# Attention2 of an eight-block transformer on one Trainium2 chip: the low parts of the second half's key and value weights on GpSimd in place of VectorE

## The chip, the cores and the metric

The kernel runs on the eight cores of one Trainium2 chip, all with the same program. Each core computes 64 of the 512 output rows: four cores share one batch, and each holds the whole sequence of its batch, rotated so that its own 64 rows come first. There is no exchange between cores. The metric is the device time in microseconds of the slowest core.

## The reference

The reference chains eight blocks over `x` (2 x 256 x 512) with a context `ctx_4096` (2 x 512 x 512): four attentions and four feed-forward blocks, each on a layer norm and added to `x`. The change lies in the fifth, called attention2 here:

```
kv = concatenate([context, latents], axis=1)          # 768 rows of 512
q = (latents @ Wq) -> 32 heads of 128
k = (kv @ Wk) -> 8 heads of 128
v = (kv @ Wv) -> 8 heads of 128
q, k = rms_norm(q, q_norm_w), rms_norm(k, k_norm_w)
probs = softmax(q . k / sqrt(128))                    # 4 query heads to a key head
out = (probs @ v) -> 4096 columns
return out @ Wo
```

`Wk` and `Wv` are 512 x 1024 each. Everything is float32, and the output is compared with a float32 result.

## The kernel before

**Products in three terms.** TensorE multiplies in a rounded format (fp32r). To come near float32, most operands are held as two parts: `hi` is the value rounded to that format by a ScalarE copy, and `lo` is the value minus `hi`. A product is three matmuls (`mm3`, L756 to L758): hi x hi, lo x hi and hi x lo. So each weight matrix that comes from memory as `raw_X` is split into `w_X_hi` and `w_X_lo` before TensorE can use it.

**Slots and steps.** Weights come in loads of 128 x 2048 elements (1 MB) into slots A, B, C and others. The order of the work is written out by hand: a function for each block returns a list of steps, and each of the five engines walks the same list and does what a step asks of it. A load is `("W", load)`, issued by SP; its split is `("HI", load, i, n)` on ScalarE (L1226) and `("LO", load, i, n)` on VectorE (L1500) or GpSimd (L1699), for piece i of n. Semaphores count the pieces. `piece` (L120) divides the columns of a piece between GpSimd (the first `share` of them) and VectorE (the rest); the share comes from the table POOL_SHARE (L85), which gives GpSimd all of `w_o4` (the output weights of attention2) and of `w_xk` (the keys of a later block), and nothing of others. `lo_parts` (L129) says how many engines take part, so how far `lo_` is counted up.

**Attention2** (`attention2_steps`, L350). There are eight key heads, worked in two halves of four. Half 0 uses loads ("C", "w_k4", 0) and ("A", "w_v4", 0), which the block before has split. Half 1 uses ("C", "w_k4", 1) and ("C", "w_v4", 1), which share slot C one after the other:

- The keys of half 1 are loaded at the start of the block. Their split in two pieces of 128 x 1024 stands behind the value tile `("V", CT, 0)`. Behind it stand the load of the values of half 1, the last value tile of half 0, the load of the queries of head 2 into raw_Q, the query norms QN, two score tiles S with their maxima and exponentials (X) and the scaling of the probabilities by 1/sum (R, on GpSimd, L1746), and then `("KN", 0, 1)`, TensorE's first matmuls with the keys of half 1.
- The values of half 1 are split at head g = 2 (`second`, L392), behind R of the units 6 and 7 and the transposition of the keys of head 4, and ahead of the split of the output weights of head 2 (`b`) and of the queries of head 4 (QT). `("V", 0, 1)`, the first value tile of half 1, follows in `fill(2)`.

TensorE waits in `weights(slot)` (L801) until all low parts of the slot are counted. SP waits for the same count before it loads the slot again, and SP's loads are issued in the order of the steps, so whatever follows such a load waits with it. On GpSimd a `LO` step waits for its rounded piece, then subtracts; the steps R, `LO` and the norm's power run in the order of the list. VectorE's other steps here take the low parts of tiles from PSUM (L1356, L1493, L1510), the maxima (L1524, L1529) and the reciprocals (L1534).

The lines that decide which engine makes a low part:

```
POOL_SHARE = {"w_gu": 0, "w_dn": 0, "w_k2": 0, "w_o4": 1, "w_xk": 1}
    share = POOL_SHARE.get(array_of(load), 0)
    return i * size, i * size + int(size * share), i * size + size
```

Of the kernel before, what the change touches and what calls it, by code (L numbers as in the profile page):

```python
# [84 lines left out]
POOL_SHARE = {"w_gu": 0, "w_dn": 0, "w_k2": 0, "w_o4": 1, "w_xk": 1}  # L85


FIRST = ("A", "w_gu", 0)


WARMING = {"x0": 18, "x1": 3, "sums": 1, "layer1": 0, "layer3": 8, "xT6": 12, "ct": 5, "xT7": 12, "rt": 8}
# [19 lines left out]
def array_of(load):  # L111
    return load[1]


def width_of(load):

    return {"w_dn": D, "w_gu": SLOT // 2}.get(array_of(load), SLOT)


def piece(step):  # L120

    _, load, i, n = step
    size = width_of(load) // n

    share = POOL_SHARE.get(array_of(load), 0)
    return i * size, i * size + int(size * share), i * size + size


def lo_parts(step):  # L129

    lo, mid, hi = piece(step)
    return int(mid > lo) + int(mid < hi)
# [103 lines left out]
def followed(block, jobs):  # L236

    out = []
    for tt in range(tiles_of(block)):
        out += [*jobs[tt], ("bn", block, tt)]  # L240
    return out + [("xn", block, tt) for tt in range(tiles_of(block))]
# [6 lines left out]
def start_steps():  # L248
    return [("start",), *followed(0, [[]] * TT), ("scale",), *[("xqT", tt) for tt in range(TT)], ("quantise",),
            ("fetch",), ("W", ("C", "w_k2", 0)), ("W", FIRST), ("sums",), *followed(1, [[("qmm", tt)] for tt in range(TT)]),  # L250
            ("W", ("dn0", "w_dn", 0)), ("W", ("B", "w_gu", 1)), ("HI", FIRST, 0, 1), ("Kp",)]

# [189 lines left out]
def build_program(nc, ins, out, blocks=8):  # L442
    ctx = ExitStack()
    with ctx:
# [736 lines left out]
        def _(act):  # L1181
# [3 lines left out]
            def do(step, block):  # L1185
# [29 lines left out]
                elif k == "HI":  # L1215
                    _, load, i, n = step
                    slot, (at, _, end) = slot_of(load), piece(step)

                    if c.any("g_full"):
# [120 lines left out]
        def _(dve):  # L1340
# [21 lines left out]
            def do(step, block):  # L1362
# [125 lines left out]
                elif k == "KT":  # L1488
                    for half in range(2):
# [4 lines left out]
                            .then_inc(sem("t_done"), 1)  # L1494
                elif k == "LO":
                    slot, (_, at, end) = slot_of(step[1]), piece(step)
                    if at < end:

# [343 lines left out]
```

## Time and profile before

| What | Value |
|---|---|
| Runs, median (lowest to highest) | 686.85 us (685.74 to 687.5), 3 runs |
| The profiled execution's own time | 688.99 us |
| Its span, slowest core (core 2) | 687.2 us |
| Spans of the eight cores | 680.4 to 687.2 us |
| Mean granted TensorE clock, cores 0 to 3 / 4 to 7 (median) | 0.982 / 0.991 |
| Busy: TensorE / VectorE / ScalarE / GpSimd | 664.8 / 448.5 / 341.2 / 120.4 us |

The span runs from the first to the last instruction of a core; the execution's time holds a little more than the span. Busy time counts what an engine computes, without waits. PE is the matmuls of TensorE and PEld its weight loads, DVE is VectorE, ACT ScalarE, POOL GpSimd, and SPq the queue of SyncE that issues the DMAs. "<-" in brackets behind a row names what ended the idle time before it.

### The profile page before, as it was taken

How to read it: one execution, taken by the hardware profiler on the slowest of the kernel's cores; microseconds unless marked ns; L12 is line 12 of the kernel's file. 1: busy time of each engine (PE TensorE's matmuls, PEld its weight loads, DVE VectorE, ACT ScalarE, POOL GpSimd, SP SyncE). 2: the span in 40 equal slices, each digit the busy share in tenths (PEclk: the TensorE clock that was granted, in tenths of full speed). 3: DMA queues.
4: the chain of work that ended last, by engine and by line, in shares of the span. 5: the costliest groups of instructions: out<-in, count | busy, mean ns of one | idle time of the engine just before them, and what ended most of it. 6: DMA issues, size and time to landing. Idle time of an engine off the chain costs nothing.

```text
span 687.2 us, 10204 instructions; the slowest of 8 cores (680.4 to 687.2 us)
## 1 busy us (share of the span) xinstructions
PE 664.8 (97%) x3845; PEld 560.4 (82%) x3846; DVE 448.5 (65%) x830; ACT 341.2 (50%) x746; POOL 120.4 (18%) x122
## 2 busy tenths in 40 slices
PE   6899999999999999999999999999999999999996
PEld 2699788888888988898887788878888889868863
DVE  6777747777776677668685667625455338968533
ACT  3556527666665566556564234435766347511101
POOL 1100011222221222112121000000242235600000
PEclk9899999999999999999999989899999999999899
DMA  8456501211111111111103245412333537576900
GB/s 242 143 184 199 199 1 52 72 62 62 62 62 62 62 62 62 62 61 63 61 1 123 92 154 185 136 48 101 146 122 124 181 127 239 200 268 234 271 31 8
DMA packets 15632, 79.49 MB, mean 116 GB/s; under 512 B 2336, under 2 KB 2592, under 8 KB 8544
## 3 DMA queue, kind: packets, MB, share of 16 engines
q1 hardware_dynamic: 15584, 78.84, 34.0%
q8 instruction: 31, 0.51, 0.3%
q14 instruction: 17, 0.14, 0.1%
HBM read 78.70 MB, written 0.13 MB: 115 GB/s over the span
## 4 chain that ended last, share of the span: by engine, by line
PE 78%; DVE 12%; issue 5%; ACT 3%; DMA 1%; POOL 0%; POOLq 0%; ACTq 0%; SPq 0%; DVEq 0%
PE banks L756 17%; PE banks L758 17%; PE banks L757 17%; PE banks L1007 7%; PE banks L774 6%; PE banks L1096 3%; PE banks L963 3%; PE banks L778 3%; DVE w_A_lo L1500 2%; PE banks L1105 2%; PE banks L1038 1%; ACT w_A_hi L1226 1%; DVE w_B_lo L1500 1%; DVE PT_lo L1356 1%; ACT w_B_hi L1226 1%
## 5 line engine op out<-in xcount | busy, mean ns | idle before, releaser
L1746 POOL TENSOR_SCALAR prob<-prob,rinv 128x768 f32<-128x768 f32 x80 | 73.7, 923 | 338.4 <-DVE rinv L1534 338.4
L1311 ACT ACTIVATE PT_hi<-banks 128x384 fp32r<-128x384 f32 x160 | 70.0, 490 | 50.4 <-PE banks L1007 49.9
L1356 DVE TENSOR_TENSOR PT_lo<-banks,PT_hi 128x384 fp32r<-128x384 f32 x160 | 81.1, 548 | 0.9 <-ACT PT_hi L1311 0.8
L1007 PE MATMUL banks<-ident,prob 128*128 128x128 f32 x480 | 66.2, 274 | 2.3 <-DVE PT_lo L1356 1.6
L1522 DVE TENSOR_REDUCE nbias<-banks 128x1 f32<-128x768 f32 x64 | 60.0, 939 | 0.0
L1304 ACT ACTIVATE prob<-banks,nbias 128x768 f32<-128x768 f32 x64 | 58.0, 907 | 4.0 <-DVE nbias L1522 3.3
L1007 PEld LDWEIGHTS banks<-ident,prob 128*128 128x128 f32 x480 | 54.0, 140 | 5.6 <-POOL prob L1746 2.6
L756 PE MATMUL banks<-KX_hi,QX_hi 128*128 128x512 f32 (+1 forms) x160 | 55.6, 348 | 0.0
L757 PE MATMUL banks<-KX_lo,QX_hi 128*128 128x512 f32 (+1 forms) x160 | 54.0, 337 | 0.0
L758 PE MATMUL banks<-KX_hi,QX_lo 128*128 128x512 f32 (+1 forms) x160 | 54.0, 337 | 0.0
L756 PE MATMUL banks<-PT_hi,VX_hi 128*128 128x512 f32 (+1 forms) x144 | 53.0, 368 | 0.0
L758 PE MATMUL banks<-PT_hi,VX_lo 128*128 128x512 f32 (+1 forms) x144 | 51.2, 355 | 0.0
L757 PE MATMUL banks<-PT_lo,VX_hi 128*128 128x512 f32 (+1 forms) x144 | 51.0, 354 | 0.0
L1226 ACT ACTIVATE w_B_hi<-raw_B 128x512 fp32r<-128x512 f32 (+2 forms) x58 | 47.6, 836 | 3.7 <-PE banks L758 3.7
L756 PE MATMUL banks<-H_hi,w_A_hi 128*128 128x256 f32 x168 | 48.4, 288 | 0.1
L758 PE MATMUL banks<-H_hi,w_A_lo 128*128 128x256 f32 x168 | 47.3, 281 | 0.0
L757 PE MATMUL banks<-H_lo,w_A_hi 128*128 128x256 f32 x168 | 47.1, 280 | 0.0
L1727 POOL TENSOR_TENSOR rstd<-var,neg_half 128x1 f32<-128x1 f32 x13 | 8.3, 640 | 208.2 <-DVE var L1391 208.2
L1500 DVE TENSOR_TENSOR w_A_lo<-raw_A,w_A_hi 128x512 fp32r<-128x512 f32 (+2 forms) x46 | 39.8, 872 | 4.7 <-ACT w_A_hi L1226 4.7
L1226 ACT ACTIVATE w_A_hi<-raw_A 128x512 fp32r<-128x512 f32 (+2 forms) x47 | 36.4, 783 | 12.5 <-PE banks L778 7.4
L1500 DVE TENSOR_TENSOR w_B_lo<-raw_B,w_B_hi 128x512 fp32r<-128x512 f32 (+2 forms) x46 | 39.8, 871 | 4.2 <-ACT w_B_hi L1226 4.1
L1356 DVE TENSOR_TENSOR OX_lo<-banks,OX_hi 128x512 fp32r<-128x512 f32 x16 | 11.1, 692 | 42.6 <-ACT OX_hi L1316 42.6
(292 smaller groups left out, 1621.7 us busy)
## 6 DMA issues: line engine op xcount, KB each, us to landing
raw_B<-in_w_o SPq DMA_DIRECT2D x15, 1024.0 KB, 5.4
raw_A<-in_w_q SPq DMA_DIRECT2D x12, 1024.0 KB, 5.3
scale<-in_scale_w SPq DMA_DIRECT2D x6, 1024.0 KB, 9.0
raw_A<-in_w_ex SPq DMA_DIRECT2D x4, 1024.0 KB, 5.2
raw_B<-in_w_ex SPq DMA_DIRECT2D x4, 1024.0 KB, 5.2
raw_C<-in_w_k SPq DMA_DIRECT2D x3, 1024.0 KB, 6.5
raw_A<-in_w_gu SPq DMA_DIRECT2D x6, 512.0 KB, 3.6
raw_Q<-in_w_q SPq DMA_DIRECT2D x3, 1024.0 KB, 9.6
```

Source lines behind the costliest of these rows:

```text
L756: nc.tensor.matmul(o, a[0], b[0], start=start, stop=False)
L757: nc.tensor.matmul(o, a[0], b[1], start=False, stop=False)
L758: return nc.tensor.matmul(o, a[1], b[0], start=False, stop=stop)
L774: nc.tensor.matmul(o, a[p], b[q], start=i + j == 0, stop=False)
L1007: m = nc.tensor.transpose(t[:, m_ * P:m_ * P + P], probs(block, u)[:, kk:kk + P], ident[:, :])
L1226: copy(w[slot][0][:, at:end], raw[slot][:, at:end], ACT.Copy).then_inc(sem("hi_" + slot), 1)
L1304: copy(probs(block, u)[:, :], S[u % 2], ACT.Exp, bias=nbias[:, u % 4:u % 4 + 1], scale=scale, accum_out=rsum[:, u % 4:u % 4 + 1]).then_inc ...
L1311: copy(turned_probs(block, u, 0, half), src, ACT.Copy).then_inc(sem("hi"), 1)
L1356: tt_(dst, src, f32(hi_), ALU.subtract).then_inc(sem(done), 1)
L1500: tt_(w[slot][1][:, at:end], raw[slot][:, at:end], f32(w[slot][0][:, at:end]), ALU.subtract)\
L1522: nc.vector.reduce_max(nbias[:, u % 4:u % 4 + 1], S[u % 2], AX.X, negate=True).then_inc(sem("bias"), 1)
L1746: nc.gpsimd.tensor_scalar(p[:, :], p[:, :], rinv[:, u % 4:u % 4 + 1], 1.0, ALU.mult, ALU.mult)\
```

## The change

Two loads are named in SECOND, the key and the value weights of half 1 of attention2. For them `piece` returns a share of 1 for GpSimd. The `LO` steps of these loads, four in all, are thus walked by GpSimd (L1699 before) and skipped by VectorE (L1500). The list of steps, the rounding, the loads and the counts stay. A name that stands in POOL_SHARE is not affected.

```
--- before.py
+++ after.py
@@ -86,6 +86,7 @@
 FIRST = ("A", "w_gu", 0)
+SECOND = (("C", "w_k4", 1), ("C", "w_v4", 1))
@@ -122,7 +123,7 @@
     _, load, i, n = step
     size = width_of(load) // n
-    share = POOL_SHARE.get(array_of(load), 0)
+    share = POOL_SHARE.get(array_of(load), 1 if load in SECOND else 0)
     return i * size, i * size + int(size * share), i * size + size
```

## Rows read from the trace of the kernel before

**Rows 1.** The page: busy time of each engine, and the chain by engine.

```profile
PE 664.8 (97%) x3845; PEld 560.4 (82%) x3846; DVE 448.5 (65%) x830; ACT 341.2 (50%) x746; POOL 120.4 (18%) x122
...
PE 78%; DVE 12%; issue 5%; ACT 3%; DMA 1%; POOL 0%; POOLq 0%; ACTq 0%; SPq 0%; DVEq 0%
```

**Rows 2.** Windows, core 2: stretch, length, PE PEld DVE ACT POOL busy, PEclk, DMA, GB/s.

```profile
479.00:530.00 51.00, 50.85 (x338) 45.23 (x337) 26.03 (x58) 34.62 (x115) 15.70 (x11) 1.00 0.40 145
...
541.00:605.00 64.00, 63.10 (x417) 56.03 (x416) 45.40 (x81) 34.35 (x71) 28.70 (x16) 1.00 0.64 214
```

**Rows 3.** Groups by form: count, busy us, mean ns of one, idle before.

```profile
L1500 DVE TENSOR_TENSOR w_C_lo<-raw_C,w_C_hi 128x1024 fp32r<-128x1024 f32 x4 | 4.7, 1225 | 0.3 <-ACT w_C_hi L1226 0.3
...
L1699 POOL TENSOR_TENSOR w_C_lo<-raw_C,w_C_hi 128x1024 fp32r<-128x1024 f32 x2 | 4.8, 2392 | 0.0
```

**Rows 4.** Timeline, place 1 (keys): start us, length us, engine, line, operation.

```profile
473.17 2.00 ACT L1226 ACTIVATE w_C_hi<-raw_C 128x1024 fp32r<-128x1024 f32 x2
...
474.25 2.36 DVE L1500 TENSOR_TENSOR w_C_lo<-raw_C,w_C_hi 128x1024 fp32r<-128x1024 f32 x2 [0.25 <-ACT w_C_hi L1226]
476.53 0.68 DVE L1356 TENSOR_TENSOR VX_lo<-banks,VX_hi 128x512 fp32r<-128x512 f32 x1
...
477.84 0.39 PE L756 MATMUL banks<-w_C_hi,H_hi 128*128 128x512 f32 x1
...
477.01 0.43 SPq L712 DMA_DIRECT2D raw_Q<-in_w_q  x1
...
492.93 3.68 PE L963 MATMUL banks<-XO,raw_Q 128*128 128x64 f32 x32
```

**Rows 5.** Timeline, place 2 (values), TensorE, ScalarE, VectorE, GpSimd and SP.

```profile
528.50 3.68 PE L963 MATMUL banks<-XO,raw_Q 128*128 128x64 f32 x32
...
529.14 1.80 POOL L1746 TENSOR_SCALAR prob<-prob,rinv 128x768 f32<-128x768 f32 x2 [11.30 <-DVE rinv L1534]
...
529.67 2.00 ACT L1226 ACTIVATE w_C_hi<-raw_C 128x1024 fp32r<-128x1024 f32 x2
...
530.76 2.38 DVE L1500 TENSOR_TENSOR w_C_lo<-raw_C,w_C_hi 128x1024 fp32r<-128x1024 f32 x2
...
532.70 5.01 POOL L1699 TENSOR_TENSOR w_B_lo<-raw_B,w_B_hi 128x1024 fp32r<-128x1024 f32 x2 [1.77 <-ACT w_B_hi L1226]
...
533.19 0.80 PE L756 MATMUL banks<-w_C_hi,H_hi 128*128 128x512 f32 x1 [1.00 <-DVE w_C_lo L1500]
...
537.78 0.33 SPq L712 DMA_DIRECT2D raw_B<-in_w_o  x1
...
552.84 2.01 ACT L1226 ACTIVATE w_B_hi<-raw_B 128x1024 fp32r<-128x1024 f32 x2
```

**Rows 6.** Timeline: two pairs of low parts on GpSimd, and VectorE beside the second.

```profile
496.76 4.75 POOL L1699 TENSOR_TENSOR w_B_lo<-raw_B,w_B_hi 128x1024 fp32r<-128x1024 f32 x2
...
574.60 5.63 POOL L1699 TENSOR_TENSOR w_B_lo<-raw_B,w_B_hi 128x1024 fp32r<-128x1024 f32 x2
...
574.36 3.62 DVE L1623 TENSOR_SCALAR raw_R<-pk 128x1024 int32<-128x1024 int32 x2
```

**Rows 7.** DMA issues by line: count, KB of one, median us from issue to landing.

```profile
raw_B<-in_w_o SPq DMA_DIRECT2D x15, 1024.0 KB, 5.4
...
raw_Q<-in_w_q SPq DMA_DIRECT2D x3, 1024.0 KB, 9.6
```

**Rows 8.** Windows for the clock: first two cores 2 and 1, the rest core 2.

```profile
527.00:541.00 14.00, 13.00 (x70) 11.10 (x69) 6.04 (x11) 7.42 (x12) 6.81 (x4) 0.88 0.06 16
...
527.00:541.00 14.00, 13.01 (x78) 11.23 (x77) 6.04 (x10) 7.42 (x13) 6.83 (x4) 1.00 0.26 89
...
533.00:536.00 3.00, 2.81 (x7) 2.25 (x8) 0.56 (x2) 1.11 (x3) 3.00 (x2) 0.50 0.00 0
...
24.00:32.00 8.00, 6.87 (x35) 6.90 (x36) 4.50 (x7) 5.39 (x11) 0.00 (x0) 0.57 0.53 138
...
620.00:650.00 30.00, 29.50 (x213) 26.72 (x212) 24.12 (x38) 3.89 (x6) 0.55 (x1) 0.91 0.82 250
```

More of the change, by code:

```diff
@@ L88 @@
 FIRST = ("A", "w_gu", 0)
+SECOND = (("C", "w_k4", 1), ("C", "w_v4", 1))
 WARMING = {"x0": 18, "x1": 3, "sums": 1, "layer1": 0, "layer3": 8, "xT6": 12, "ct": 5, "xT7": 12, "rt": 8}
@@ L123, in piece @@
     size = width_of(load) // n
-    share = POOL_SHARE.get(array_of(load), 0)
+    share = POOL_SHARE.get(array_of(load), 1 if load in SECOND else 0)
     return i * size, i * size + int(size * share), i * size + size
```

## The prediction

> **What bounds the kernel now.** I read the page first: TensorE is busy for 97% of the span of 687.2 us and 78% of the chain that ended last is its own work, against 12% for VectorE [rows 1]. So an edit on VectorE or GpSimd costs or brings time only where TensorE waits for the edited piece. The windows show that there is little slack to absorb a delay: between 479 and 530 us TensorE is busy for 50.85 of 51 us, between 541 and 605 for 63.10 of 64 [rows 2]. A matmul that starts late there shifts all that follow. Next I asked for the moved pieces: four VectorE subtractions of 128x1024, 1225 ns each, while the same subtraction with the same shape on GpSimd, which the cross keys use already, takes 2392 ns [rows 3]. Last I read the two places in order of time. They differ.
>
> Place 1 is the key weights [rows 4]. ScalarE rounds the halves from 473.17, VectorE starts the first low part at 474.25, and TensorE's first matmul of the second half's keys starts at 477.84 without having waited: the low parts were done at about 476.6, when VectorE went on to the next value tile (476.53; records overlap by some 0.1 us). The slack is about 1.2 us.
>
> Place 2 is the value weights [rows 5]. TensorE ends its queries at 528.50 + 3.68 = 532.18 and then waits 1.00 us for VectorE's second low part, which ends at 530.76 + 2.38 = 533.14; it starts at 533.19. So the moved work stands on the path already, with 0.05 us from its end to the matmul.
>
> **The change, part by part.** SECOND makes `piece` give the whole of these two loads to GpSimd. VectorE skips four instructions (L1500), GpSimd gets four (L1699). Counts on `lo_C` stay, as one piece per step is still added; ScalarE's rounding, all DMAs and the order of the steps stay.
>
> The price of a pair on GpSimd is 4.75 us where it runs undisturbed, as at 496.76, against 5.63 us at 574.60, where VectorE's nibble shifts run beside it [rows 6]. I take 4.75, because in both new stretches VectorE has only instructions with a PSUM source, or of one column, beside it; 5.63 is the upper end.
>
> Place 1: GpSimd is idle (its first job after the weights is the probabilities, which need the scores) and can start as VectorE did, at 474.25. It ends at 474.25 + 4.75 = 479.00, the matmul follows at 479.05 in place of 477.84: **+1.2 us**. With 5.63 it would be +2.1. Nothing gives this back: VectorE's value tile now comes some 0.4 us earlier, but its consumer is far behind in TensorE's queue. Behind GpSimd's pair stands the scaling of the first probabilities, not needed before TensorE has done the keys and the next queries. Behind SP's wait on `lo_C` stand the load of the value weights and that of raw_Q, issued at 477.01 and then at about 479.4; its reader is the matmul at 492.93, 15.9 us later, against a landing of 9.6 us for such a load [rows 7]. 2.4 us late it still lands some 5 us early, counting TensorE's own shift. Cost nothing.
>
> Place 2: GpSimd must first scale two tiles of probabilities, until 529.14 + 1.80 = 530.94; the first half of the weights is rounded half way through ScalarE's 2.00 us from 529.67, a little earlier. So it starts at 530.94, ends at 530.94 + 4.75 = 535.69, and the matmul starts at 535.74 in place of 533.19: **+2.55 us** (+3.4 with 5.63). TensorE's wait grows from 1.0 to 3.55 us. Behind the pair on GpSimd stand the low parts of the output weights, which ran from 532.70 for 5.01 us; they now run from 535.69 to about 540.4, 2.7 us later. SP waits for these before it loads raw_B again (537.78, now about 540.5); ScalarE reads that load at 552.84, and such a load lands in 5.4 us [rows 7], so 6 us or more are left. The loads queued behind it on SP have readers later still. Cost nothing. The 2.4 us freed on VectorE bring nothing: its next piece waits for ScalarE, and the chain at this place ran through the low parts alone.
>
> The clock is the term with no clean row. After the present wait of 1.0 us core 2 runs at 0.50 of full speed, the 1.2 GHz level, from 533 to 536 [rows 8]. In 527 to 541 us cores 0, 2 and 6 show a mean of 0.88 and the five others 1.00 (a row of each kind stands); 0.12 x 14 us is 1.7 us lost, so 3.4 us at half speed. Core 2 issues 70 matmuls there and core 1 78, which at 0.23 us each (the spacing at full speed) is 1.6 to 1.8 us; I take 1.6. So the slowest core pays for one low stretch already. With a wait of 3.55 us I expect it on all cores, which adds nothing on core 2 unless it lasts longer. Lower end: the low stretch falls into the idle time and nothing is paid, -1.6. Upper end: near 24 us there is a low stretch twice as long (a mean of 0.57 over 8 us, 3.4 us lost, so 6.8 us at half speed) [rows 8]; 3.4 less the 1.6 already paid is +1.8. I take **+0.4**, nearer to the stretch seen at this very place. At place 1 I take none: TensorE does dense 512-column work on both sides of a wait of only 1.2 us.
> By the Trainium skill ("TensorE: Matmul & The Clock Gate", part 1 and the section on HAM oscillation) idle gaps take the array to half its clock and sustained work is needed to bring it back. By that rule every core would pay at place 2, where three of eight do now; the slowest core would pay what it pays today or more, and the sum would stay at 3.75 or above.
>
> Sum: 1.2 + 2.55 + 0.4 = **+4.15 us**. The profiled execution took 688.99 us, 1.8 us more than its span, and would come to 693.1. It stands 2.1 us above the median of the runs, 686.85; the difference carries over, and 686.85 + 4.15 = **691.0 us**.
>
> **The rivals.** About 0.3% (2.06 us) is what a measurement of this kernel can tell from no change.
> - Contention on the memory side: each pair takes 5.63 instead of 4.75 us, 0.9 more at each place, 692.8. For it, the row at 574.60; against it, VectorE runs no instruction of that kind in the new stretches. Chance 0.07.
> The Trainium skill ("SBUF — State Buffer", Who interferes with whom) has VectorE and GpSimd exclude one another only if VectorE uses two ports or two SBUF inputs; by it this rival would be nil and the sum would keep 4.75 for a pair. The row at 574.60 shows the two running beside one another, each longer, so I keep its price as a bound.
> - The low clock lasts twice as long, 3.75 + 1.8 = 5.55, so 692.4. For it, the longer wait. Chance 0.12.
> - The low clock falls into the wait: 3.75 - 1.6 = 2.15, so 689.0. Chance 0.10.
> - Place 1 costs nothing, since GpSimd starts earlier or a later wait takes the shift up: 691.0 - 1.2 = 689.8. Against it, 0.15 us of idle time in the 51 us behind [rows 2]. Chance 0.06.
> - Not slower: the later stretch of reduced clock goes. Between 620 and 650 us the mean granted clock is 0.91 [rows 8], 0.09 x 30 = 2.7 us lost. It falls to 0.81 while all cores work densely; if the new pauses keep it away, the net is 4.15 - 2.7 = +1.4, 688.3, within the bound. It decides from 2.1 us given back. Against it, 90 us of dense work lie between. Chance 0.04.
> - The load is not matched and VectorE goes on: 686.85. The tuples in SECOND are those of the steps, so 0.01.
>
> **How the numbers follow.** The forecast has the remaining 0.60. The range goes from the hidden low clock (689.0, and 0.1 for the spread of runs) to contention and a long low stretch in part together, 693.2: 688.9 to 693.2. Slower by over 0.3% (above 688.9): the forecast, the first two rivals, the fourth, half of the third, less a little for what I can't see: 0.90. Same 0.08, faster 0.02; for faster GpSimd would have to finish its pair within 1.24 us of 530.94, before TensorE is free at 532.18, and a single half takes 2.39.
>
> **What would show it.** Right: four w_C_lo instructions more on GpSimd of about 2.38 us, none on VectorE in this stage; a new wait of some 1.2 us of TensorE for GpSimd before the second half's first keys; the wait before its first values at some 3.6 us in place of 1.0; a low clock behind it on all or nearly all cores; equal spacing of everything between and behind. Wrong: no wait at place 1, pairs far from 4.75 us, a new wait for a load, or a total that differs from the two waits by more than the clock explains.

## The result, and the profile after

The change costs time: 694.9 us, median of 5 runs, against 686.85 us of 5 runs of the kernel before beside it. In some executions of either kernel the cores of one die run at a lower clock and take longer, in two of the five here (714.57 and 723.89 us); the ratios of this document leave them out. The ratio is 1.0111, with an interval of 1.0092 to 1.0130; on 686.85 that is +7.6 us (+6.3 to +8.9). Forecast were +4.15 us and 691.0, with 693.2 as the upper end. The direction was forecast right, the size was not.

The profiled execution took 694.69 us (before 688.99). The page of after, the heading, the chain by engine and the busy times:

```profile
span 692.9 us, 10205 instructions; the slowest of 8 cores (686.2 to 692.9 us)
...
PE 77%; DVE 12%; issue 5%; ACT 3%; POOL 2%; DMA 1%; POOLq 0%; ACTq 0%; SPq 0%; DVEq 0%
...
PE 666.4 (96%) x3846; PEld 560.3 (81%) x3846; DVE 443.7 (64%) x826; ACT 340.7 (49%) x746; POOL 129.1 (19%) x126
```

Against [rows 1] VectorE has four instructions less, GpSimd is 8.7 us busier, and GpSimd's share of the chain went from 0 to 2%. The group of w_C_lo on GpSimd has grown from two instructions to six; its three numbers are the shortest, median and longest in ns, then come the starts of the first and the last in us:

```profile
L1700 POOL TENSOR_TENSOR w_C_lo<-raw_C,w_C_hi x6: 2344/2384/2397, 473.0 to 599.0; 128x1024 fp32r<-128x1024 f32 x6
```

Timeline of after, core 1 (the slowest), place 1, the counterpart of [rows 4]:

```profile
473.03 4.73 POOL L1700 TENSOR_TENSOR w_C_lo<-raw_C,w_C_hi 128x1024 fp32r<-128x1024 f32 x2 [35.04 <-ACT w_C_hi L1227]
...
477.81 0.50 PE L757 MATMUL banks<-w_C_hi,H_hi 128*128 128x512 f32 x1 [1.08 <-POOL w_C_lo L1700]
```

The pair took 4.73 us, and TensorE waits 1.08 us for it, where it did not wait before. Place 2, the counterpart of [rows 5]:

```profile
528.55 3.68 PE L964 MATMUL banks<-XO,raw_Q 128*128 128x64 f32 x32
529.18 1.79 POOL L1747 TENSOR_SCALAR prob<-prob,rinv 128x768 f32<-128x768 f32 x2 [11.30 <-DVE rinv L1535]
...
530.93 4.66 POOL L1700 TENSOR_TENSOR w_C_lo<-raw_C,w_C_hi 128x1024 fp32r<-128x1024 f32 x2
...
535.64 0.79 PE L757 MATMUL banks<-w_C_hi,H_hi 128*128 128x512 f32 x1 [3.40 <-POOL w_C_lo L1700]
...
536.23 0.63 PE L758 MATMUL banks<-w_C_lo,H_hi 128*128 128x512 f32 x1
536.66 0.63 PE L759 MATMUL banks<-w_C_hi,H_lo 128*128 128x512 f32 x1
...
540.30 0.33 SPq L713 DMA_DIRECT2D raw_B<-in_w_o  x1
...
541.35 0.40 PE L758 MATMUL banks<-w_C_lo,H_hi 128*128 128x512 f32 x1
541.59 0.40 PE L759 MATMUL banks<-w_C_hi,H_lo 128*128 128x512 f32 x1
```

Scaling, pair, matmul follow one another as forecast, and the wait is 3.40 us in place of 1.00. Then look at the starts of the matmuls, all of the same shape: 0.43 us apart at 536.23, 0.24 us apart at 541.35. So TensorE works at half clock for almost 6 us behind the wait. Windows of after show the clock (columns as in [rows 2]); core 1, then core 3:

```profile
531.00:543.00 12.00, 8.60 (x33) 6.88 (x31) 1.11 (x2) 3.75 (x6) 9.23 (x4) 0.72 0.06 14
...
548.00:564.00 16.00, 16.00 (x97) 14.74 (x96) 7.23 (x17) 8.39 (x18) 6.46 (x4) 0.82 0.26 92
```
```profile
531.00:543.00 12.00, 8.60 (x33) 7.00 (x33) 1.31 (x3) 4.17 (x7) 9.65 (x5) 0.72 0.00 0
543.00:566.00 23.00, 23.00 (x141) 20.15 (x140) 9.19 (x20) 10.53 (x21) 6.49 (x4) 1.00 0.44 143
```

A mean of 0.72 over 12 us is 3.4 us of full speed lost, so 6.8 us at half: twice the stretch in [rows 8]. And core 1 has a second stretch that [rows 8] do not have at this place, a mean of 0.82 from 548 to 564 us with TensorE busy throughout. Core 3 has none. The granted clock itself is 0.81 there, for 15.1 us; it is called the 0.81 stretch from here on.

To see where the time went I cut each core's trace at the starts of four TensorE groups: the queries of head 0, those of head 4 (528.55 on core 1, the first row of the fence for place 2), the transposition of unit 6's probabilities, and the one ahead of the second feed-forward block. Stage 1 holds place 1, stage 2 place 2, and stage 3 the work behind it. The last two landmarks of after, core 1:

```profile
548.90 0.96 PE L1008 MATMUL banks<-ident,prob 128*128 128x128 f32 x6
...
627.82 0.63 PE L826 MATMUL banks<-ident,xn 128*128 128x128 f32 x4
```

Their difference, 78.92 us, is stage 3 of that core. Before and after, in us:

| | stage 1 | stage 2 | stage 3 |
|---|---|---|---|
| before | 63.06 on all cores | 15.33 on five, 16.8 to 16.9 on three | 76.9 on all |
| after | 64.4 on all | 19.9 to 20.5 on cores 0 to 5, 19.3 on 6 and 7 | 78.9 on cores 0, 1; 76.9 on 2, 3; 77.4 on 4 to 7 |
| core 1 | +1.4 | +5.0 | +2.0 |

Core 1 went from 684.4 to 692.9 us, +8.5; its three stages hold 8.4 of it. Core 2, from whose rows the forecast was made, had paid for a low clock at place 2 already: its stages grew by 1.37, 3.52 and nothing, 4.8 us together, and its span only from 687.2 to 689.7, as it came to stage 1 2.4 us earlier than in before. So the slowest core of after is another one. Three things were to be told apart: the two waits, the half clock behind place 2, and the 0.81 stretch.

### The profile page after: what moved, and what is told of

The parts are those of the page before. It is cut to its first block, busy times and chain, and to the rows that moved or that the text cites. A ratio compares the mean times of both kernels' runs of the same rounds, so it can differ in the third digit from the quotient of the medians.

```text
span 692.9 us, 10205 instructions; the slowest of 8 cores (686.2 to 692.9 us)
## 1 busy us (share of the span) xinstructions
PE 666.4 (96%) x3846; PEld 560.3 (81%) x3846; DVE 443.7 (64%) x826; ACT 340.7 (49%) x746; POOL 129.1 (19%) x126
## 4 chain that ended last, share of the span: by engine, by line
PE 77%; DVE 12%; issue 5%; ACT 3%; POOL 2%; DMA 1%; POOLq 0%; ACTq 0%; SPq 0%; DVEq 0%
PE banks L757 17%; PE banks L759 16%; PE banks L758 16%; PE banks L1008 7%; PE banks L775 5%; PE banks L1097 3%; PE banks L964 3%; PE banks L779 2%; PE banks L1106 2%; DVE w_A_lo L1501 2%; POOL w_C_lo L1700 1%; PE banks L1039 1%; ACT w_A_hi L1227 1%; DVE w_B_lo L1501 1%; DVE w_dn_lo L1501 1%
```

## The experiments

"Fillers" are matmuls of ones into a bank that nobody reads, issued ahead of the wait. Times are ratios to the kernel before with their intervals, stages and waits those of each kernel's profiled execution. Kernels without a ratio (e11 to e14) ran once or twice, so only their traces are used.

### Each half of the change alone

```
e1:  SECOND = (("C", "w_k4", 1),)
e2:  SECOND = (("C", "w_v4", 1),)
```

> Only the key weights of half 1 go to GpSimd. My theory, that the time follows TensorE's waits and what a long wait does to its clock: one new wait of 1.1 us at place 1, the old wait of 1.0 us at place 2, no low stretch of 6.8 us and no new stretch at 0.81 near 548 us, so about +1.1 us, 688.0. Rival, that any work moved to GpSimd shifts the cores into the 0.81 stretch: it shows here too, +3.9 us, 690.8.

> Only the value weights of half 1 go to GpSimd. My theory: the wait at place 2 is 3.4 us, the clock behind it is at half for 6.8 us (some 3 us lost) and a stretch at 0.81 follows near 546 us on some cores (2.8 us lost), so +6 to +7 us, 693 to 694. Rival, that the two places add evenly with what TensorE waits: 2.4 of 3.5 parts of the whole, +5.2 us. Rival, that the clock plays no part: +2.4 us, 689.3.

Keys alone: 1.0007 (0.9980 to 1.0034). TensorE waits 1.1 us at place 1 and 1.0 at place 2, stage 1 is 64.4 us, and stages 2 and 3 are 15.33 and 76.9 on all eight cores. The traces show the +1.36 us; the ratio can't tell it from nothing, as its interval goes from -1.4 to +2.3 us. Values alone: 1.0050 (1.0034 to 1.0066), +3.4 us, where +6 to +7 was expected. The wait is 3.4 us, stage 2 19.1 to 19.8, stage 3 76.9: there is no 0.81 stretch, and the half clock lasts 6.8 us on three cores and 3.4 us on five. So most of the cost is at place 2, where the stage grew by 3.8 to 4.5 us over 15.33, more than the 2.4 us by which the wait grew. The two halves add up to +3.9 us, less than the whole change in any of its measurements (+5.5 to +7.6); with the intervals that wide, this is left open.

### The change with TensorE kept busy in the gap of place 2

```
# changed kernel, TensorE's step ("V", 0, 1), ahead of its wait; warm(bank, n) issues n fillers
+                    warmed = (k, m_, chunk) == ("V", 0, 1)
+                    if warmed:
+                        warm(bank_g(), 16)     # e12: 8
```

> The change with 16 more matmuls of ones (bf16, 512 columns), whose result is overwritten, on TensorE ahead of the first value tile of half 1, to fill its wait at place 2. My theory: both waits still cost 3.5 us, but the clock stays at full speed behind place 2 and the stretch at 0.81 near 548 us is gone or rarer, so about +3.5 us, 690.4, or 1 us less where the kernel before had paid a low stretch. Rival, that the rest of the loss is contention or late loads: as the change, +7.6 us, 694.5.

The timeline of this kernel, core 4, with sixteen fillers (L800), and its window:

```profile
527.94 3.62 PE L800 MATMUL banks<-ones_bf 128*128 128x512 bf16 x16
...
531.53 0.51 PE L757 MATMUL banks<-w_C_hi,H_hi 128*128 128x512 f32 x1
...
531.87 0.40 PE L758 MATMUL banks<-w_C_lo,H_hi 128*128 128x512 f32 x1
```
```profile
526.00:541.00 15.00, 15.00 (x80) 11.24 (x80) 2.59 (x6) 5.82 (x9) 10.20 (x5) 1.00 0.15 54
```

The values still start some 3.4 us after the queries end, and they start at full clock: 0.40 us a matmul where after had 0.63. Stage 2 is 17.76 us on all eight cores. Full clock and the longer wait thus make 17.76 - 15.33 = 2.43 us, and what after has over 17.76, 1.5 to 2.7 us, is the half clock. The ratio is 1.0036 (1.0014 to 1.0058), and 1.0032 (1.0011 to 1.0054) when it was repeated as e10. The change alone had 1.0081 (1.0053 to 1.0109) measured beside e10, as e9 below: three fifths of its cost are gone with the fillers. Whether they would also have kept away the 0.81 stretch isn't shown, as neither e9 nor e10 was granted 0.81 anywhere. They are no cure; the waits stay.

> The change with TensorE's wait at place 2 filled by 16 matmuls. Place 1 adds 1.4 us and place 2 adds 2.4 us, no half clock there, +3.8 us less what the kernel before pays at half clock, 2.5 to 3.5 us. If the 0.81 stretch near 548 us comes from the array's return from half clock, it is gone here though this chip shows 0.81 near 397 us; if it comes from the cores being brought into step by the wait, it shows here as well and adds 2 us.

> The change with 8 matmuls in the wait at place 2, so that TensorE stands still for some 1.6 us in place of 3.4. If the half clock follows the length of the still time, low stretches are rarer and none lasts 6.8 us: the stage of place 2 is 17.75 us on some cores and at most 19.2 us on the others. If any wait of over 1 us is enough, all cores show 19.2 us or more.

With eight fillers a wait is left. Timeline and window of e12, core 4:

```profile
528.01 1.89 PE L800 MATMUL banks<-ones_bf 128*128 128x512 bf16 x8
...
531.58 0.49 PE L757 MATMUL banks<-w_C_hi,H_hi 128*128 128x512 f32 x1 [1.68 <-POOL w_C_lo L1703]
```
```profile
526.00:541.00 15.00, 13.32 (x72) 10.47 (x72) 2.61 (x6) 5.88 (x9) 10.24 (x6) 1.00 0.24 69
```

A wait of 1.68 us behind 1.89 us of dense matmuls brought no half clock on any core (stage 2: 17.75 on eight), while in before 1.00 us right behind the queries' 64-column matmuls did on three. That is one execution, but place 1 says the same. TensorE waits there for 1.08 to 1.11 us, behind matmuls of 256 and 512 columns, and on all 72 cores of the nine executions with that wait (after, e1, e3, e8, e9, e10, e12, e13, e14) the clock stays at full. The window around it in after, core 1:

```profile
472.00:484.00 12.00, 10.92 (x56) 8.93 (x55) 5.38 (x12) 7.66 (x22) 6.56 (x4) 1.00 0.43 145
```

Behind 3.7 us of 64-column matmuls a slightly shorter wait of 1.0 us brought it on 4 of 24 cores (three in before, one in e11, none in e1). So the length of the wait alone does not decide; the traces point to the wait together with what TensorE did ahead of it.

### The kernel before, filled, or with its own low parts made twice

```
e5:  the same lines in the kernel before, warm(bank_g(), 5)
e4:  # VectorE's LO in the kernel before, ahead of the same subtraction
+    if step[1] == ("C", "w_v4", 1):
+        chain(tt_(w[slot][1][:, at:end], raw[slot][:, at:end],
+                  f32(w[slot][0][:, at:end]), ALU.subtract))
```

> The kernel before with 5 more matmuls of ones on TensorE in its wait of 1.0 us at place 2. My theory: the wait stays, the low stretch of 3.4 us near 530 us no longer shows on any core, so 0 to -1.6 us, about -0.7 us. Rival, that the clock falls there whatever TensorE does in the wait: no change.

> The kernel before, but VectorE takes each low part of the value weights of half 1 twice, one after the other, so that TensorE waits some 3.5 us at place 2 with nothing moved to GpSimd. My theory: as with the value weights on GpSimd, +6 to +7 us, with a low stretch of 6.8 us and a stretch at 0.81 near 546 us. Rival, that it matters that GpSimd does the work: only the longer wait, +2.5 us, 689.4.

With five fillers (1.24 us) the kernel before has neither wait nor half clock at place 2: 0.9970 (0.9949 to 0.9992), -2.1 us, although no useful work moved. The fillers only cover the wait of 1.0 us (stage 2 is 15.33 on all eight), so what they bring at this place is the low clock, which takes 1.4 to 1.6 us on each core that has it (stage 2 of before); the interval (0.5 to 3.5 us) holds that. Expected was at most -1.6, and the rest is not explained.

One thing that can blur such small differences lies behind stage 3. From the last landmark to the end the cores of e1 to e16 take 62.5 to 67.7 us, whatever the kernel. Much of that is a wait of TensorE near 641 to 656 us, on some cores none, on others up to 3.3 us. Timeline of e11, core 0:

```profile
644.32 1.90 DVE L1632 TENSOR_TENSOR dq<-dq,scale 128x512 f32<-128x512 int32 x3 [3.69 <-DMA scale<-in_scale_w]
...
646.96 4.20 PE L1105 MATMUL banks<-raw_B,inT 128*128 128x512 f32 x6 [2.96 <-DVE inT L1458]
```

VectorE waits for a load of scales and TensorE for VectorE, and on 20 of these 128 cores 3.4 us at half clock lie beside the wait. The mean of this part over the cores was 65.3 us in e11 and 63.3 in e5, one execution each; whether the kernels differ in it is not shown. So the stages tell more of one or two microseconds than a ratio does.

The doubled low parts were to be a wait of 3.5 us without GpSimd. They became more. Timeline of e4, core 1, VectorE and GpSimd:

```profile
526.15 1.23 DVE L1501 TENSOR_TENSOR w_C_lo<-raw_C,w_C_hi 128x1024 fp32r<-128x1024 f32 x1
...
527.42 1.22 DVE L1502 TENSOR_TENSOR w_C_lo<-raw_C,w_C_hi 128x1024 fp32r<-128x1024 f32 x1
...
528.09 6.03 POOL L1701 TENSOR_TENSOR w_B_lo<-raw_B,w_B_hi 128x1024 fp32r<-128x1024 f32 x2 [1.78 <-ACT w_B_hi L1226]
...
528.56 3.37 DVE L1501 TENSOR_TENSOR w_C_lo<-raw_C,w_C_hi 128x1024 fp32r<-128x1024 f32 x1
...
531.96 3.24 DVE L1502 TENSOR_TENSOR w_C_lo<-raw_C,w_C_hi 128x1024 fp32r<-128x1024 f32 x1
```

Once GpSimd's low parts of the output weights run beside them, the same subtractions take 3.37 and 3.24 us in place of 1.22, and GpSimd's pair 6.03 in place of 4.75. The wait came out at 7.7 us, half clock lasted 6.8 to 10.2 us, part of it inside the wait, stage 2 was 23.3 to 24.8 us, the ratio 1.0108 (1.0082 to 1.0134). So a long wait for VectorE brings the half clock too, and that the low parts are made on GpSimd isn't needed for it; how much a wait of 3.5 us for VectorE costs, the run doesn't say, and stage 3 stayed 76.9 here even behind the longest wait.

### The change once more, for the 0.81 stretch

> The change itself, beside the kernel before on the chip of these experiments. If the stretch at 0.81 near 548 us is a third of its cost, it must cost less where the clock shows no such stretch: 3.5 us of waits and about 1 us of longer low clock, +4.5 us, ratio 1.0065. If the first measurement's ratio of 1.0111 comes from the waits and the low clock alone, it is the same here, +7.6 us.

> The change once more. From the stages of the runs so far: place 1 adds 1.4 us, place 2 adds 2.4 us of waiting and 1.3 or 2.7 us of half clock (a low stretch of 3.4 or 6.8 us), and a stretch at 0.81 behind it costs 2.0 us where it lasts 15.1 us and 0.5 us where it lasts 3.9 us. If this chip shows 0.81 near 397 us on a core, I expect it again near 546 us on some cores and +7 to +8 us; if it shows none, +5 to +6.5 us.

> The kernel before, for its stages on this chip: 63.06 us for the stage with place 1, 15.3 us for that with place 2 on cores without a low stretch and 16.8 us on cores with one (up to half of the cores), no 0.81 between 530 and 600 us.

e8 and e9 are the changed kernel, e11 the one before. Ratios: 1.0090 (1.0069 to 1.0112) and 1.0081 (1.0053 to 1.0109), so +6.2 and +5.5 us on 686.85. The waits are again 1.1 and 3.4 us and stage 1 is 64.4. Stage 2 has a mean over the cores of 19.7 and 20.2 us (after: 20.0), against 15.5 in e11, where one core has 16.8 and seven 15.3. Stage 3 is 76.9 on every core: no 0.81 stretch. The last pair with the same question is the change (e13) and the change filled (e14):

> The change, to see whether a chip that grants 0.81 near 397 us grants it again near 548 us. Where it shows 0.81 near 397 us: again near 546 us on some cores, the stage behind place 2 at 77.4 or 78.9 us in place of 76.9. Where it does not: no 0.81 anywhere and 76.9 us.

> The change with the wait at place 2 filled. Where this chip shows 0.81 near 397 us: if the stretch near 548 us comes from the return from half clock, the stage behind place 2 is 76.9 us on all cores; if it comes from the wait as such, 77.4 to 78.9 us. The stage of place 2 is 17.76 us in any case.

Neither shows it: stage 3 is 76.9 in both. In fact none of the sixteen executions e1 to e16 was granted 0.81 at any time, where before and after both were, with stretches that start near 397, between 415 and 428 and between 632 and 644 us. So these runs could not test what sets it off. e13 has the half clock in its plainest form. Its windows on core 1, ahead of and behind the wait:

```profile
530.00:536.00 6.00, 3.04 (x28) 2.90 (x27) 2.01 (x4) 4.96 (x8) 6.00 (x4) 0.95 0.00 0
536.00:542.00 6.00, 5.56 (x13) 4.41 (x14) 0.00 (x0) 0.03 (x1) 5.03 (x3) 0.50 0.00 0
```

Here all eight cores have 6.8 us at half clock (0.50 is 1.2 GHz); stage 2 is 20.0 to 20.5, while e14 has 17.76.

### The split of the values moved ahead

```
e6 (on the kernel before) and e7 (on the changed one):
-    ... ("T", 2 * g + 1), *s1, *x0, *x1, ...
+    ... ("T", 2 * g + 1), *s1, *(second if g == 2 else []), *x0, *x1, ...
-    ... *(second if g == 2 else []), *b, ...
+    ... *b, ...
e7 too:
-    ("QT", 0), ("W", ("B", "w_o4", 0)), ("KT", 0), ("V", CT, 0), *split(second_k, 2), ...
+    *split(second_k, 2), ("QT", 0), ("W", ("B", "w_o4", 0)), ("KT", 0), ("V", CT, 0), ...
```

> The kernel before with the split of the value weights of half 1 moved ahead of the exponentials of units 6 and 7, still on VectorE. My theory: the low parts are done before TensorE is free, so the wait of 1.0 us at place 2 goes and with it the low stretch: -1.0 to -2.6 us, about -1.7 us. Rival, that ScalarE's rounding ahead of the exponentials makes TensorE wait for the next probabilities: 0 or slower.

> The change with both splits earlier in the list: that of the keys ahead of the first queries, that of the values ahead of the exponentials of units 6 and 7. My theory: GpSimd's pairs of 4.7 us end before TensorE needs them, both waits go, and the time is that of the values split early on VectorE, -1.0 to -2.6 us against the kernel before. Rival, that the move to GpSimd costs by itself (contention, its later work late): at least 2 us above that.

Timeline of e7, core 7, place 2:

```profile
521.33 4.71 POOL L1700 TENSOR_TENSOR w_C_lo<-raw_C,w_C_hi 128x1024 fp32r<-128x1024 f32 x2 [8.88 <-ACT w_C_hi L1227]
...
526.01 1.79 POOL L1747 TENSOR_SCALAR prob<-prob,rinv 128x768 f32<-128x768 f32 x2
527.77 4.76 POOL L1700 TENSOR_TENSOR w_B_lo<-raw_B,w_B_hi 128x1024 fp32r<-128x1024 f32 x2
...
526.63 0.48 PE L757 MATMUL banks<-w_C_hi,H_hi 128*128 128x512 f32 x1
```

GpSimd's pair ends at 526.04, ahead of the matmul at 526.63 that reads it, and there is no wait. On VectorE (e6, which moves the values alone, as the keys cost no wait there) the result is the same: 0.9966 (0.9951 to 0.9982) against 0.9967 (0.9950 to 0.9985) on GpSimd. Stage 1 is 63.1 and stage 2 14.1 us on all cores of both. Repeated, they came to 0.9965 (0.9946 to 0.9984) and 0.9975 (0.9950 to 0.9999).

> Both splits earlier, on GpSimd: no wait at either place, 63.05 and 14.1 us for the two stages, no half clock at place 2; about 0.33% below the kernel before, 1% below the change.

> Values split early on VectorE: 63.06 and 14.1 us, 0.34% below the kernel before, the same as the run beside it within 0.1%.

So which engine makes the low parts makes no difference that shows once they are started in time, and either version is some 0.3% (2 us; all four intervals lie below 1) faster than the kernel before and about 1% faster than the change. Of the 2 us the stages show 1.2 us on every core (15.33 to 14.13). The fillers of e5, which move nothing, had 0.9970, and the ratios don't tell e5 from e6 and e7.

## Why the prediction was right in part

**Place 1, forecast +1.2 us: right.** A wait of 1.08 us, stage 1 longer by 64.42 - 63.06 = 1.36 (means over the cores).

**Place 2, forecast +2.55 us: right.** Counted from the start of the queries, the pair started after 2.38 us (forecast 2.44) and took 4.66 us, and the first matmul began after 7.09 us (7.24). The stage at full clock is 2.43 us longer (e3). The two waits together make 3.79 us where the sum had 3.75. SP's load of raw_B went out 11.75 us after that start (12.0). That the times themselves agree too, 530.93 against 530.94, is chance: the forecast counted on core 2 without the 1.2 us of place 1, and the row is of core 1. No load, score or probability became late: with fillers stage 3 is 76.9 as before.

**The clock, forecast +0.4 us: the step that failed.** Its sum for the slowest core was off in two ways, and a third thing was not in it.

First, the length. I took a stretch close to that of [rows 8], 3.4 us, as the likely one, and gave one twice as long a chance of 0.12. Behind the 3.4 us wait the half clock came on 40 of 40 cores (after, e2, e8, e9, e13), for 6.8 us on 28 of them, and cost 1.3 to 2.7 us over the stage without it. On core 1 the 6.8 us begin at 534.5, so 1.1 us of them fall into the wait and 5.7 us behind it cost half their length, 2.85; measured are 20.35 - 17.76 = 2.6. On core 2 itself it cost 20.29 - 17.76 = 2.5 us where 1.4 had been paid before, so +1.1 in place of +0.4.

Second, what is paid already. I set 1.6 us against it, since core 2 of the one profiled execution had such a stretch; its stage 2 shows 16.77 - 15.33 = 1.44. But behind the 1.0 us wait only 4 of 24 cores paid (three in before, one in e11, none in e1). What the median's slowest core has paid lies between nothing and that, and core 2 was the slowest in part because it had drawn the low clock. Core 1, which had not, became the slowest, and its stage 2 grew by 5.0 us. The difference of means over the cores, 20.0 against 15.9 us in stage 2, is 4.1 us, and 4.2 to 4.8 for e8, e9 and e13 against e11, where only one core in eight pays before; I had allowed 2.95 there. With stage 1 that gives +5.5 to +6.2. e8 and e9 measured +6.2 and +5.5, with intervals that reach from +3.6 to +7.7.

By the Trainium skill ("TensorE: Matmul & The Clock Gate", HAM oscillation) idle gaps take the array to half clock, and the sum by it stayed at 3.75 or above, with every core paying at place 2. That every core pays is what the traces show, 40 of 40.

Third, the stretch at 0.81. I had it only as something that might go away (the rival at 688.3). It stayed (near 643 us on core 1) and appeared behind place 2 as well, for 2.0 us on cores 0 and 1 and 0.5 us on cores 4 to 7, and brings core 1 from +6.4 to +8.4. The later stretch in [rows 8] is of the same kind, and in before no core has one behind place 2. That the return from half clock sets it off is only a guess: no experiment ran where it was granted, and it stays open. It would account for the distance from +5.5 or +6.2 to +7.6, though the intervals of these ratios overlap.

**The rivals.** Contention (692.8): the moved pairs took 4.66 and 4.73 us, so none. Low clock twice as long (692.4): the mechanism that came, still short of what was measured. Low clock hidden in the wait, place 1 free, not matched: refuted by the rows above. The direction, at 0.90, was right; the range ended too low, since its upper end combined a long stretch with the credit of 1.6 us.

## What to carry to other kernels

A wait on the critical path costs its length and the clock behind it: here 2.4 us more of wait became 4.1 to 4.8 us. Count the clock from a core that has not paid it yet, over all cores and executions, not from the slowest core of one trace, which can be the slowest because it paid. And before moving work to another engine, look whether it can simply start earlier: that kernel was 2 us faster here, and the choice of engine made no difference.

## What was not expected of the hardware

- VectorE's subtraction with both inputs in SBUF went from 1.22 to 3.37 us with GpSimd's beside it, and GpSimd's pair from 4.75 to 6.03: both are slowed, VectorE far more. By the Trainium skill ("SBUF — State Buffer", Who interferes with whom) a VectorE instruction with two SBUF inputs contends with a GpSimd instruction that reads SBUF; the trace agrees.
- 1.68 us idle behind dense 512-column matmuls left the clock at full on 8 of 8 cores, and 1.1 us behind matmuls of 256 and 512 columns on 72 of 72; 1.0 us idle behind 3.7 us of 64-column matmuls halved it on 4 of 24, and 3.4 us at the same place on 40 of 40.
